# A two-layer attention and feed-forward kernel on 8 cores: own rotation sums on VectorE, quarters and slots' sums over two banks, weights rounded late

## The chip, the cores and the metric

One Trainium2 chip; the kernel runs as one program on 8 cores, each on its own rows, with no exchange between them. The metric is the device time of the slowest core in microseconds (us). Engines: TensorE (PE in the profile; PEld are its weight loads), VectorE (DVE), ScalarE (ACT), GpSimd (POOL) and SyncE (SP, which only starts transfers).

## The reference

Two batches of 2048 tokens of 256 values. A layer norm, then two attention layers with residuals (16 query heads, 4 key heads of 16), then layer norm, residual, and a gated feed-forward part of 704 columns whose inputs and weights are rounded to 4 bits in blocks of 16.

```python
def global_latent_attn(x, wq, w_kv_down, w_k_up, w_v_up, wo):
    q = split_heads(x @ wq, H)
    latent = x @ w_kv_down
    k = split_heads(latent @ w_k_up, KVH)
    v = split_heads(latent @ w_v_up, KVH)
    q, k = (rope(q, BASE_G), rope(k, BASE_G))
    q, k = (qk_norm(q), qk_norm(k))
    ...
    return merge_heads(sdpa(q, k, v, causal)) @ wo
def local_gqa_attn(x, wq, wk, wv, wo):
    ...
    mask = (diff >= 0) & (diff < WIN)
    ...
x = x + global_latent_attn(rmsnorm(x, norm1_w), ...)
x = x + local_gqa_attn(rmsnorm(x, norm2_w), ...)

def fp4_quant_dequant(x):
    ...
    scale = jnp.max(jnp.abs(xb), axis=-1, keepdims=True) / 6.0
    ...
gate = fp4_linear(x, w_gate)
y = fp4_linear(x, w_up)
h = jax.nn.silu(gate) * y
return fp4_linear(h, w_down)

x = x + _layernorm(attn(_layernorm(x)))
x = x + _layernorm(ffn(_layernorm(x)))
```

## The kernel before

Each core owns two chunks of 256 tokens of one batch (block 0 early, block 1 late in the sequence), in four tiles of 128 tokens, and a fifth tile of the 64 tokens ahead of each chunk (the halo). Its own tiles are numbered 0 to 4 in the order in which they are worked on. Beside them it computes the keys and values of 14 tiles that lie before (the past): 8 that are always past for block 1 (fixed), and 6 in 3 slots, each of which is past for one of the two blocks, told by a flag.

The work in stages. **Opening:** the first layer's weights are folded on PE (`fold`), copied out of PSUM by ScalarE (`w1_copy`, L925 to L931, two copies) and VectorE (`take_w1`, L1107), then each own tile is projected (`qkv`, L583), copied (`qkv_copy`), rotated (`rotate_tile`, three products on VectorE, L519 and L522; then the sum on POOL, `rot_step`, L1488), normalised (`unit_q` on VectorE, `unit_k` on POOL) and turned on PE (`turn`), and its turned keys are copied twice (`k_copies`). **Global attention:** 48 bursts. A burst is one piece of scores on PE (`scores`, L623), two exponentials on ScalarE (`exps`, a half each) and one sum over values on PE (`sums`, L725). Bursts 0 to 7 are among own tiles, 8 to 19 the slots (flex), 20 to 27 the halos, then fixed ones and the local ones of layer two, up to burst 51. The sums of several bursts gather in one PSUM bank (bank 6, a chain; there are 20), which VectorE then takes (`take_own`, `take_past`, `take_late`) before the next chain may open: `acc_free` counts the takes. **Layer two:** its five items go through `wo`, `join`, `turn_x1`, `qkv2`, `rotate2`, `turn2` between the bursts. The last, item 4, must be done before burst 50. **Feed-forward weights:** eight chunks, each rounded in 6 steps on VectorE (`round_weights`, lines 219 to 229, through `fp4_step`), scaled on POOL (`scale_weights`) and turned on VectorE (`turn_weights`); `centre_down` follows the last. **Feed-forward tiles:** for each of four tiles `output`, `x2`, two normalisations, `z`, its rounding, `turn_z`, the gate and up products in quarters (`gate_up`, L859; tiles 0 and 1 in four single quarters in bank 7, tiles 2 and 3 in pairs), `gate` on ScalarE and `hid_step` on VectorE, `round_h`, `dequantise_h`, `turn_h`, `down_` (L895) and `y`, the result. `keep_busy` (L556) issues products that nobody reads; `busy` does so in the last stage.

The order on each engine is fixed: every step has a planned time in the table `PLAN`, and an engine issues its steps sorted by it. An engine works strictly in that order, and a step that waits holds all behind it.

```python
def planned(*steps):
    todo = [(PLAN[name][n], step, n) for name, step, count in steps for n in range(count)]
    for _, step, n in sorted(todo, key=lambda x: x[0]):
        step(n)
```

Bank 7 is shared by many steps of layer two and the feed-forward part, in the order of the list `SHARED`: `shared_bank` makes each wait until the one before it in the list was read.

## Time and profile before

| | us |
|---|---|
| median of 3 runs (lowest, highest) | 255.44 (254.09, 267.01) |
| the profiled execution | 254.36 |
| its span on the slowest core (0) | 252.8 |
| spans of the eight cores | 249.9 to 252.8 |
| busy on that core: PE, DVE, ACT, POOL | 213.8, 176.4, 152.2, 106.4 |

The span is from a core's first to its last instruction; 1.6 us of the profiled execution lie outside it. Times in the rows are us from the start of the span. The granted clock is 1.0 at 2.4 GHz and 0.5 at 1.2 GHz. A matrix product in 32 bits is two instructions in the trace.

### The profile page before, as it was taken

How to read it: one execution, taken by the hardware profiler on the slowest of the kernel's cores; microseconds unless marked ns; L12 is line 12 of the kernel's file. 1: busy time of each engine (PE TensorE's matmuls, PEld its weight loads, DVE VectorE, ACT ScalarE, POOL GpSimd, SP SyncE). 2: the span in 40 equal slices, each digit the busy share in tenths (PEclk: the TensorE clock that was granted, in tenths of full speed). 3: DMA queues.
4: the chain of work that ended last, by engine and by line, in shares of the span. 5: the costliest groups of instructions: out<-in, count | busy, mean ns of one | idle time of the engine just before them, and what ended most of it. 6: DMA issues, size and time to landing. Idle time of an engine off the chain costs nothing.

```text
span 252.8 us, 6246 instructions; the slowest of 8 cores (249.9 to 252.8 us)
## 1 busy us (share of the span) xinstructions
PE 213.8 (85%) x2030; PEld 122.0 (48%) x2030; DVE 176.4 (70%) x414; ACT 152.2 (60%) x279; POOL 106.4 (42%) x126
## 2 busy tenths in 40 slices
PE   6698789999876878999999899988997846989773
PEld 5456545646332334665543355443464333667552
DVE  3337888775999877789896854555676777458850
ACT  2118446885666776777898657988656626144331
POOL 3058562573899660355486102111321181423710
PEclk9959999999999999999999999999999999799998
DMA  5999203700000000000000000000000000000001
GB/s 121 269 331 307 80 0 117 241 1 3 0 3 0 3 1 4 0 5 0 3 3 3 0 4 3 0 3 1 3 0 1 3 1 0 0 23 0 1 23 41
DMA packets 4783, 10.10 MB, mean 40 GB/s; under 512 B 464, under 2 KB 2448, under 8 KB 4624
## 3 DMA queue, kind: packets, MB, share of 16 engines
q1 hardware_dynamic: 4336, 9.19, 11.8%
q10 hardware_dynamic: 416, 0.52, 0.9%
q8 instruction: 17, 0.28, 0.4%
q14 instruction: 14, 0.11, 0.1%
HBM read 9.18 MB, written 0.52 MB: 38 GB/s over the span
## 4 chain that ended last, share of the span: by engine, by line
PE 51%; issue 13%; DVE 12%; ACT 12%; POOL 6%; DMA 3%; SPq 1%; ACTq 1%; DVEq 1%; POOLq 0%
PE PS L655 16%; PE PS L723 11%; PE PS L904 5%; PE PS L873 5%; ACT probs L982 5%; PE PS L590 3%; DMA xb<-in_xb 3%; PE PS L820 2%; POOL ARENA L237 2%; PE PS L800 2%; PE PS L611 2%; PE PS L846 2%; POOL x L1486 2%; ACT ARENA L1041 1%; DVE SH L1212 1%
## 5 line engine op out<-in xcount | busy, mean ns | idle before, releaser
L982 ACT ACTIVATE probs<-PS 128x1024 f32<-128x1024 f32 (+1 forms) x104 | 97.3, 987 | 32.9 <-PE PS L655 32.4
L723 PE MATMUL PS<-probs,vals 128*32 128x512 f32 (+3 forms) x496 | 55.1, 532 | 6.1 <-DVE SB L1212 3.7
L237 POOL TENSOR_TENSOR ARENA<-ARENA 128x544 f32<-128x544 f32 (+3 forms) x30 | 38.1, 1269 | 48.3 <-DVE ARENA L229 46.0
L873 PE MATMUL PS<-ffT,ARENA 128*128 128x352 f32 x64 | 21.5, 470 | 3.9 <-DVE ARENA L1397 3.3
L655 PE MATMUL PS<-q,kpast 32*128 32x256 f32 (+1 forms) x384 | 23.0, 360 | 1.6 <-ACT probs L982 1.2
L723 PEld LDWEIGHTS PS<-probs,vals 128*32 128x32 f32 (+1 forms) x496 | 11.2, 107 | 24.4 <-issue 22.6
L655 PEld LDWEIGHTS PS<-q,kpast 32*128 32x128 f32 x384 | 16.0, 184 | 12.1 <-issue 11.9
L655 PE MATMUL PS<-qsel,kpast 32*128 32x256 f32 (+1 forms) x288 | 17.3, 360 | 2.8 <-ACT probs L982 2.7
L655 PEld LDWEIGHTS PS<-qsel,kpast 32*128 32x128 f32 x288 | 12.0, 184 | 14.3 <-issue 14.2
L559 PE MATMUL PS<-averages 128*128 128x128 f32 x114 | 16.5, 298 | 1.4 <-POOL eps L1460 1.4
L238 POOL TENSOR_TENSOR ARENA<-ARENA 128x544 f32<-128x544 f32 (+3 forms) x15 | 16.6, 1108 | 2.1
L873 PEld LDWEIGHTS PS<-ffT,ARENA 128*128 128x128 f32 x64 | 11.3, 189 | 12.0 <-issue 7.3
L559 PEld LDWEIGHTS PS<-averages 128*128 128x128 f32 x114 | 15.4, 211 | 2.8 <-issue 2.2
L904 PE MATMUL PS<-ffT,ARENA 128*128 128x256 f32 (+1 forms) x48 | 13.8, 436 | 2.3 <-ACT ARENA L1080 2.3
L225 DVE SCALAR_TENSOR_TENSOR ARENA<-ARENA 128x544 f32<-128x544 f32 (+3 forms) x17 | 13.6, 799 | 0.9
L219 DVE TENSOR_REDUCE ARENA<-ARENA 128x34 f32<-128x544 f32 (+3 forms) x17 | 11.0, 645 | 3.1 <-PE PS L611 2.3
L904 PEld LDWEIGHTS PS<-ffT,ARENA 128*128 128x128 f32 (+1 forms) x48 | 9.5, 213 | 5.6 <-issue 4.3
L1060 ACT ACTIVATE ARENA<-PS 128x176 f32<-128x176 f32 (+1 forms) x12 | 4.4, 363 | 12.7 <-PE PS L873 12.7
L1541 POOL TENSOR_SCALAR small<-small 128x1 f32<-128x1 f32 x5 | 1.0, 204 | 26.0 <-ACT unit L987 25.9
L590 PE MATMUL PS<-w,ARENA 128*128 128x384 f32 x20 | 9.4, 644 | 2.8 <-DVE w L1109 2.8
L1547 POOL TENSOR_TENSOR rot<-rot,rot_s 128x320 f32<-128x320 f32 x5 | 4.3, 862 | 16.6 <-DVE rot_s L522 16.6
L519 DVE TENSOR_TENSOR rot<-qkv_s,rope 128x320 f32<-128x320 f32 x10 | 4.9, 490 | 7.7 <-ACT qkv_s L935 4.1
(153 smaller groups left out, 378.8 us busy)
## 6 DMA issues: line engine op xcount, KB each, us to landing
ARENA<-in_xkT SPq DMA_DIRECT2D x3, 512.0 KB, 11.3
ARENA<-in_xk SPq DMA_DIRECT2D x3, 512.0 KB, 12.0
ARENA<-in_w_gu SPq DMA_DIRECT2D x1, 1408.0 KB, 8.1
ARENA<-in_w_dn SPq DMA_DIRECT2D x1, 768.0 KB, 9.9
xb<-in_xb SPq DMA_DIRECT2D x1, 640.0 KB, 7.4
out<-xb SPq DMA_DIRECT2D x4, 128.0 KB, 1.7
w<-in_l_wqkv SPq DMA_DIRECT2D x1, 384.0 KB, 12.4
w<-in_g_wq ACTq DMA_DIRECT2D x1, 256.0 KB, 3.9
```

The source lines that it names most:

```text
L219: return v.tensor_reduce(s[:, 0, 0:nb], blocks(src), AXIS_X, ALU.max, apply_absolute_value=True)
L225: return v.scalar_tensor_tensor(out=blocks(x), in0=blocks(src), scalar=PRED, in1=s[:, 2, 0:nb].unsqueeze(2).to_broadcast([P, nb, FB]), op0 ...
L237: return eng.tensor_tensor(x, m, x, ALU.subtract)
L238: return eng.tensor_tensor(blocks(dst), blocks(x), s[:, 1, 0:nb].unsqueeze(2).to_broadcast([P, nb, FB]), ALU.mult)
L559: pe.matmul(PS[:, bank, 0:P], averages[:], averages[:], start=True, stop=True)
L590: last = pe.matmul(PS[:, QKV_BANK[i], 0:QKVC], xbT[:, i, k, :], w1[:, k, :], start=(k == 0), stop=(k == DC - 1))
L611: last = pe.matmul(PS[:, PAST_BANK, P * j:P * j + P], xkT[:, k, P * (lo + j):P * (lo + j + 1)], w1[:, k, D:QKVC], start=(k == 0), stop=(k ...
L655: mm = lambda dst, lhs, rhs, start, stop=True: pe.matmul(dst, lhs, rhs, start=start, stop=stop, skip_group_check=True)
L723: return pe.matmul(dst, lhs, rhs, start=start, stop=stop, skip_group_check=True)
L873: last = pe.matmul(PS[:, bank, 0:2 * QUARTER], zT[i % 2][:, k, :], wgu[:, k, 2 * QUARTER * q:2 * QUARTER * (q + 1)], start=(k == 0), stop= ...
L904: last = pe.matmul(PS[:, DOWN_BANK[i], 0:D], fhT[i % 2][0:fw, k, :], wdn[0:fw, k, :], start=(k == 0), stop=(k == len(FC) - 1))
L982: act.activation(probs[:, n % PBUFS, 2 * side:2 * side + 2, 0:w], PS[:, b:b + 2, 0:w], ACT.Exp, scale=SCALE).then_inc(exp_done, 1)
```

## The change

- **Rotation.** The sum of a tile's rotated parts goes from POOL to VectorE, right behind the three products (after a wait for them).
- **Two banks for sums.** The second chain of each slot gathers in bank 7 in place of bank 6 (`SUM_BANK`). A chain waits only until the last chain of its own bank was taken; in bank 7 it waits for the copies of all past keys as well. Layer two's first `wo` waits until the sums in bank 7 were taken.
- **First feed-forward tile.** Its quarters alternate between banks 7 and 5. Those in bank 5 wait for the exponentials of burst 47 and for the bank's last reader in place of `SHARED`.
- **Weights.** Chunks 0 to 3 are rounded where they were. Chunks 4 to 7 start at 116 in the plan (before 92.86), and are turned at 130, 134, 145 and 154 (before 111, 124, 132 and 138); `centre_down` stands at 156 (before 139).
- **Idle products.** The groups of `busy` go from 6 (30 products) to 18 (60). Four groups in the opening get smaller or go (8 to 5, 5 to 4, 4 and 2 to none).
- **Order.** All planned times are new. `take_w1` stands ahead of the statistics of the own tiles.

```diff
-    moments=(9.37, 10.6, 12.19, 26.28, 28.59, 30.17, 31.76, 32.99, 35.19, 37.05),
-    take_w1=(11.81,),
+    take_w1=(8.35,),
+    moments=(9.44, 10.67, 13.62, 27.78, 29.47, 31.04, 33.26, 35.12, 41.24, 42.48),
...
+SUM_BANK = [7 if c in range(len(OWN_CHAINS) + 1, len(OWN_CHAINS) + 2 * SLOTS, 2) else 6 for c in range(len(CHAINS))]
+
+
+def bank_free(burst):
+
+    c = chain_of(burst)
+    return max([n + 1 for n in range(c) if SUM_BANK[n] == SUM_BANK[c]], default=0)
+
...
-GATES = [(i, [q], [7]) for i in range(2) for q in range(4)] + [(2, [0, 1], [4, 5]), (2, [2, 3], [4, 5]), (3, [0, 1], [0, 1]), (3, [2, 3], [2, 3])]
+
+GATES = [(0, [q], [7 if q % 2 == 0 else 5]) for q in range(4)] + [(1, [q], [7]) for q in range(4)] + [(2, [0, 1], [4, 5]), (2, [2, 3], [4, 5]), (3, [0, 1], [0, 1]), (3, [2, 3], [2, 3])]
...
-SHARED = [("kv", 0), ("kv", 1), ("kv", 2), ("turn_past", 0), ("turn_past", 1), ("kv", 3), ("turn_past", 2), ("turn_past", 3), ("wo", 0),
-          ("wo", 1), ("turn_x1", 0), ("turn_x1", 1), ("qkv2", 0), ("turn2", 0), ("qkv2", 1), ("wo", 2), ("turn_x1", 2), ("qkv2", 2),
-          ("turn2", 1), ("turn2", 2), ("wo", 3), ("turn_x1", 3), ("qkv2", 3), ("output", 0), ("turn2", 3), ("output", 1), ("turn_z", 0),
-          ("gate_up", 0), ("turn_z", 1), ("gate_up", 1), ("gate_up", 2), ("gate_up", 3), ("gate_up", 4), ("gate_up", 5), ("gate_up", 6),
-          ("gate_up", 7), ("turn_h", 0), ("turn_h", 1), ("down", 0), ("turn_h", 2), ("turn_h", 3), ("down", 1)]
-
-
-
-BUSY = [(8, 19), (3, 20), (6, 20), (2, 20), (7, 20), (4, 20)]
+SHARED = [("kv", 0), ("kv", 1), ("kv", 2), ("turn_past", 0), ("kv", 3), ("turn_past", 1), ("turn_past", 2), ("turn_past", 3), ("wo", 0),
+          ("wo", 1), ("turn_x1", 0), ("turn_x1", 1), ("qkv2", 0), ("qkv2", 1), ("turn2", 0), ("wo", 2), ("turn_x1", 2), ("qkv2", 2),
+          ("turn2", 1), ("turn2", 2), ("wo", 3), ("output", 0), ("turn_x1", 3), ("qkv2", 3), ("output", 1), ("turn2", 3), ("turn_z", 0),
+          ("gate_up", 0), ("turn_z", 1), ("gate_up", 2), ("gate_up", 4), ("gate_up", 5), ("gate_up", 6), ("gate_up", 7), ("turn_h", 0),
+          ("turn_h", 1), ("down", 0), ("turn_h", 2), ("turn_h", 3), ("down", 1)]
+
+
+
+BUSY = [(4, 19), (8, 19), (2, 19), (2, 19), (5, 20), (2, 20), (2, 20), (2, 20), (2, 20), (2, 20), (6, 20), (2, 20), (2, 20), (8, 20),
+        (4, 20), (2, 20), (3, 20), (2, 20)]
...
-        acc = PS[:, 6, :]
+        def acc_of(burst):
+            return PS[:, SUM_BANK[chain_of(burst)], :]
...
             def qkv(i):
                 if i == 0:
-                    keep_busy(2, 4)
...
-                        keep_busy(8, 6)
+                        keep_busy(5, 6)
...
@@ -636,7 +651,6 @@
                     tiles = own_tile(1, o) + 1
                     if n == 1:
                         pe.wait_ge(own1["qkv_out"], 5)
-                        keep_busy(4, 4)
...
                 n = AT["halo", 0, o, 0] if kind == "halo1" else AT[SUMS[m]]
                 if m == 0:
-                    keep_busy(5, 6)
+                    keep_busy(4, 6)
...
                 if m == 0:
                     pe.wait_ge(ones_done, 2)
-                    pe.wait_ge(own1["k_out"], 2 * 2)
 
                 if SUMS[m] in OPENING:
-                    after(pe, acc_free, chain_of(SUMS[m]))
+                    after(pe, acc_free, bank_free(SUMS[m]))
+                    if SUM_BANK[chain_of(SUMS[m])] == PAST_BANK:
+                        pe.wait_ge(past["k_out"], 2 * len(GROUPS))
+                acc = acc_of(SUMS[m])
...
                     pe.wait_ge(mix_own[blk][o], 2)
                 if n == 0:
                     pe.wait_ge(late_in, 64)
+                    pe.wait_ge(acc_free, max(c + 1 for c in range(len(CHAINS)) if SUM_BANK[c] == MID_BANK[0]))
...
                 elif i == 2:
                     pe.wait_ge(exp_done, 2 * LAST_GLOBAL + 2)
+                    pe.wait_ge(f["hid_done"], gates(0))
...
                 pe.wait_ge(f["zT_out"], i + 1)
                 if i < 2:
                     pe.wait_ge(w_turned, -(-WT * D // WCHUNK))
-                    shared_bank("gate_up", m)
+                    if banks == [7]:
+                        shared_bank("gate_up", m)
+                    else:
+                        pe.wait_ge(exp_done, 2 * LAST_GLOBAL + 2)
+                        after(pe, f["hid_done"], m - 1 if m > 1 else 0)
...
@@ -1129,6 +1151,8 @@
                 if i == 0:
                     v.wait_ge(rope1_in, 16)
                 rotate(v, rot[:, i:i + 1, :], rot_s[:, i:i + 1, :], qkv_s[:, i:i + 1, 0:QKC], rope1[:, i:i + 1, :, :], QKH, own1["rot_parts"])
+                v.wait_ge(own1["rot_parts"], 3 * (i + 1))
+                v.tensor_tensor(rot[:, i, :], rot[:, i, :], rot_s[:, i, :], ALU.add).then_inc(own1["rot_done"], 1)
...
                 v.wait_ge(pv_mm, summed(CHAINS[n]))
+                acc = acc_of(CHAINS[n])
...
                 count = len(OWN_CHAINS) + n + 1
                 v.wait_ge(pv_mm, summed(PAST_CHAINS[n]))
+
+                v.wait_ge(acc_free, count - 1)
+                acc = acc_of(PAST_CHAINS[n])
...
                 v.wait_ge(pv_mm, summed(LATE_CHAINS[n]))
+                acc = acc_of(LATE_CHAINS[n])
...
-            def rot_step(i):
-                pool.wait_ge(own1["rot_parts"], 3 * (i + 1))
-                pool.tensor_tensor(rot[:, i, :], rot[:, i, :], rot_s[:, i, :], ALU.add).then_inc(own1["rot_done"], 1)
-
...
             planned(("clear", clear, 1), ("ones", ones, 2), ("token_factor", token_factor, 5), ("residual", residual, BT),
-                    ("rot", rot_step, BT), ("unit_k", unit_k, BT), ("values", values, BT), ("past_rot", past_rot, 4), ("past_unit", past_unit, 4),
+                    ("unit_k", unit_k, BT), ("values", values, BT), ("past_rot", past_rot, 4), ("past_unit", past_unit, 4),
```

VectorE's row in the opening, from behind the folding to the first rotation, before (`w<-PS` is the copy of the folded weights, BN_STATS the statistics, `rot` and `rot_s` the parts of the rotation):

```order
L1118 BN_STATS stats<-xb 128x6 x2
L1121 BN_AGGR mv<-stats 128x2 x2
L1118 BN_STATS stats<-xb 128x6 x2
L1121 BN_AGGR mv<-stats 128x2 x2
L1109 COPY w<-PS 128x256
L1118 BN_STATS stats<-xb 128x6
L1121 BN_AGGR mv<-stats 128x2
L1124 TENSOR_SCALAR small<-mv 128x5
L519 TENSOR_TENSOR rot<-qkv_s,rope 128x320
L522 TENSOR_TENSOR rot_s<-qkv_s,rope 128x160 x2
```

and now:

```order
L1131 COPY w<-PS 128x256
L1140 BN_STATS stats<-xb 128x6 x2
L1143 BN_AGGR mv<-stats 128x2 x2
L1140 BN_STATS stats<-xb 128x6 x2
L1143 BN_AGGR mv<-stats 128x2 x2
L535 TENSOR_TENSOR rot<-qkv_s,rope 128x320
L538 TENSOR_TENSOR rot_s<-qkv_s,rope 128x160 x2
L1155 TENSOR_TENSOR rot<-rot,rot_s 128x320
L1140 BN_STATS stats<-xb 128x6
L1143 BN_AGGR mv<-stats 128x2
```

The copy of the weights moved from behind four statistics to the front, the last statistics behind the first rotation, and each rotation has its sum behind it.

PE's row around item 4 of layer two, before (`wo,mix` to a 256-wide result is `wo` or `output`, 128x352 a quarter, `w,x1T` is `qkv2`, `averages` are idle products, `first,unit` is `turn2`, `packed` opens burst 50's scores):

```order
L800 MATMUL PS<-wo,mix 128x256 x2
L856 MATMUL PS<-first,ARENA 128x128 x2
L723 MATMUL PS<-probs,vals 32x4x64 x4
L809 MATMUL PS<-first,x 128x128 x2
L873 MATMUL PS<-ffT,ARENA 128x352 x2
L820 MATMUL PS<-w,x1T 128x384 x2
L846 MATMUL PS<-wo,mix 128x256 x2
L873 MATMUL PS<-ffT,ARENA 128x352 x2
L559 MATMUL PS<-averages 128x128 x8
L832 MATMUL PS<-first,unit 128x128 x3
L873 MATMUL PS<-ffT,ARENA 128x352 x2
L655 MATMUL PS<-packed 128x4x64 x8
```

and now:

```order
L874 MATMUL PS<-first,ARENA 128x128 x2
L817 MATMUL PS<-wo,mix 128x256 x2
L895 MATMUL PS<-ffT,ARENA 128x352 x2
L826 MATMUL PS<-first,x 128x128 x2
L895 MATMUL PS<-ffT,ARENA 128x352 x2
L737 MATMUL PS<-probs,vals 32x4x64 x4
L837 MATMUL PS<-w,x1T 128x384 x2
L895 MATMUL PS<-ffT,ARENA 128x352 x2
L575 MATMUL PS<-averages 128x128 x4
L864 MATMUL PS<-wo,mix 128x256 x2
L575 MATMUL PS<-averages 128x128 x8
L849 MATMUL PS<-first,unit 128x128 x3
```

Between `wo` and `qkv2` two quarters now stand where one stood. Behind `qkv2` there are two up to burst 50, as before. The fifth stands further ahead, before burst 49's scores.

## Rows read from the trace of the kernel before

**Rows 1.** Spans and mean granted clock of two cores.

```profile
core 0: 252.8 us, clock 0.976
...
core 4: 250.0 us, clock 0.993
```

**Rows 2.** Core 0 by stage: stretch, length, busy us of PE, PEld, DVE, ACT, POOL, clock, DMA.

```profile
12.00:30.00 18.00, 15.34 (x79) 10.19 (x79) 12.20 (x40) 8.49 (x24) 12.08 (x17) 0.81 0.82 262
...
60.00:80.00 20.00, 16.47 (x176) 6.77 (x168) 18.75 (x31) 13.55 (x17) 16.49 (x16) 1.00 0.00 1
...
120.00:140.00 20.00, 19.68 (x198) 9.32 (x194) 16.02 (x37) 17.24 (x26) 13.11 (x14) 1.00 0.01 2
...
200.00:210.00 10.00, 6.41 (x29) 3.87 (x30) 7.34 (x17) 2.71 (x9) 6.96 (x6) 1.00 0.00 1
```

**Rows 3.** Core 0, timeline of the opening: start, length, engine, line, operation, idle before.

```profile
9.89 0.37 ACT L928 COPY w<-PS 128x256 f32<-128x256 f32 x1 [0.27 <-PE PS L580]
...
10.65 0.75 DVE L1118 BATCH_NORM_STATS2 stats<-xb 128x6 f32<-128x256 f32 x2 [4.72 <-DMA xb<-in_xb]
...
12.53 0.42 DVE L1109 COPY w<-PS 128x256 f32<-128x256 f32 x1
...
13.21 9.43 PE L590 MATMUL PS<-w,ARENA 128*128 128x384 f32 x20 [2.77 <-DVE w L1109]
...
16.20 0.48 ACT L935 COPY qkv_s<-PS 128x384 f32<-128x384 f32 x1 [5.93 <-PE PS L590]
...
16.85 0.49 DVE L519 TENSOR_TENSOR rot<-qkv_s,rope 128x320 f32<-128x320 f32 x1 [3.00 <-ACT qkv_s L935]
...
18.00 0.86 POOL L1490 TENSOR_TENSOR rot<-rot,rot_s 128x320 f32<-128x320 f32 x1 [0.18 <-DVE rot_s L522]
...
25.53 1.12 DVE L1145 TENSOR_SCALAR kown<-PS,first 128x128 f32<-128x128 f32 x4
...
34.37 1.94 ACT L982 ACTIVATE probs<-PS 128x1024 f32<-128x1024 f32 x2 [3.57 <-PE PS L655]
```

**Rows 4.** Core 0, one stretch of the idle time before the projections, columns as above.

```profile
12.00:13.00 1.00, 0.00 (x0) 0.00 (x0) 0.98 (x5) 0.00 (x0) 0.00 (x0) 0.50 0.95 300
```

**Rows 5.** Core 4, timeline of the opening.

```profile
12.00 0.37 ACT L928 COPY w<-PS 128x256 f32<-128x256 f32 x1 [0.27 <-PE PS L580]
...
12.91 6.69 PE L590 MATMUL PS<-w,ARENA 128*128 128x384 f32 x20 [0.36 <-DVE w L1109]
...
31.86 1.94 ACT L982 ACTIVATE probs<-PS 128x1024 f32<-128x1024 f32 x2 [3.57 <-PE PS L655]
```

**Rows 6.** Core 0, a line of the waits, and PE's timeline in the slots' bursts.

```profile
PE PS L723 <- DVE SB L1212: 3.7, 4, 1.1
...
74.80 1.15 PE L655 MATMUL PS<-qsel,kpast 32*128 32x256 f32 x16 [0.57 <-ACT probs L982]
...
78.08 1.15 PE L655 MATMUL PS<-qsel,kpast 32*128 32x256 f32 x16
...
80.78 1.15 PE L655 MATMUL PS<-qsel,kpast 32*128 32x256 f32 x16 [0.57 <-ACT probs L982]
```

**Rows 7.** Core 0, timeline of the end.

```profile
188.70 1.95 PE L559 MATMUL PS<-averages 128*128 128x128 f32 x16
...
200.22 1.42 PE L873 MATMUL PS<-ffT,ARENA 128*128 128x352 f32 x4 [0.41 <-DVE ARENA L1397]
...
222.66 0.48 DVE L1417 SCALAR_TENSOR_TENSOR xb<-PS,ARENA,xb 128x256 f32<-128x256 f32 x1 [4.56 <-ACT ARENA L1045]
```

**Rows 8.** Core 0, two down-projections in the chain of waits: start, length.

```profile
216.58 4.72 PE PS L904 x12
...
234.89 3.04 PE PS L904 x12
```

**Rows 9.** Core 0, one step of the weights' rounding (ns min/median/max), and VectorE from 121.2 to 165.6.

```profile
L221 DVE TENSOR_SCALAR ARENA<-ARENA x8: 140/723/1123, 64.3 to 128.9; 128x34 f32<-128x34 f32 x8
...
sum 44.40, PE 42.81 PEld 20.03 DVE 30.04 ACT 35.55 POOL 14.77; mean PE 21.41 PEld 10.01 DVE 15.02 ACT 17.77 POOL 7.38
```

More of the change, by code:

```diff
@@ L166 @@
[L166 to L175 removed]
+    centring=(3.18, 4.42),
@@ new lines @@
+    fold=(3.54, 8.18),
+    ones=(5.3, 8.0),
+    fold_copy=(6.34,),
+    w1_copy=(8.35, 8.77),
+    take_w1=(8.35,),
+    qkv=(8.9, 10.36, 11.67, 12.96, 14.27),
+    moments=(9.44, 10.67, 13.62, 27.78, 29.47, 31.04, 33.26, 35.12, 41.24, 42.48),
+    qkv_copy=(10.53, 11.84, 13.13, 14.44, 16.15),
+    square=(11.23, 12.54, 13.83, 15.14, 16.85),
+    rotate=(11.88, 15.16, 17.33, 20.69, 23.84),
+    token_factor=(14.46, 30.85, 32.7, 36.51, 43.86),
+    lengths=(14.65, 19.68, 20.18, 23.33, 27.27),
```

197 lines of the change are left out of this document (94 added, 103 removed).

## The prediction

> **What bounds it now.** I read the spans of the cores, then the busy times by stage, then the timeline of the opening on the slowest core and on core 4, then the waits, and last the timeline of the end. The spans [rows 1] run from 249.9 to 252.8 us, core 0 the slowest. By stage [rows 2] no engine binds throughout: from 12 to 30 us PE works 15.34 of 18 us, but at a granted clock of 0.81; from 60 to 80 VectorE is the full one (18.75 of 20); from 120 to 140 PE is (19.68 of 20); from 200 on everybody waits for somebody (PE 6.41 of 10). So a change can gain in the opening and in the end by shorter chains, in the middle only by less PE work or fewer waits of PE.
>
> The opening on core 0 [rows 3]: ScalarE has its last copy of the folded weights out at 10.26 us (9.89 + 0.37). The third copy is VectorE's. It stands behind four statistics that wait for the xb load until 10.65, and runs at 12.53. PE, idle since 10.44, starts the first projection at 13.21, and by then the clock has gone to 0.50, and the mean from 12 to 30 is 0.81 [rows 2, 4]. So the first tile comes out at 16.20, three us after the start, and all ten products take 9.43 us. Core 4 [rows 5] gets its folded weights only at 12.37, but its clock is up: PE starts at 12.91, needs 6.69 us for the ten products, and burst 1's exponentials start at 31.86, against 34.37 on core 0 [rows 3]. Its span is 2.8 us shorter than core 0's, so a lead won in the opening is carried through to the end almost whole.
>
> **The opening, changed.** The weights' copy moves ahead of the statistics; two idle products ahead of the projections go; each rotation's sum (POOL, 0.86 us a tile, between VectorE's last product and both normalisations [rows 3]) becomes a fourth VectorE operation. VectorE has no such operation of 320 columns with two plain inputs; the nearest row is its own product of 320 columns, 0.49 us. Bounds: 0.42 (256 columns, [rows 3]) to 0.86 (POOL's). I take 0.49, with 0.1 for the wait between. Added: 5 x 0.59 = 3.0 us on VectorE; removed: 4.3 us of POOL and two hand-overs a tile.
>
> I walk VectorE, which is full here. Core 4, with weights at 12.37 as before: projection at 12.45, the first tile 1.34 us later (a fifth of 6.69), copied out by 14.5. A rotation so far is 1.0 us (16.85 to shortly ahead of POOL's sum at 18.00), now 1.6; two statistics are 0.75, so the last one with its reckoning is taken as 0.8; a tile's lengths or queries are taken as 0.45 (256 columns copied: 0.42); a tile's two key copies are 0.56 (1.12 for four). In the new order: rotation 0 to 16.1; statistics, lengths 0: 17.4; rotation 1, queries 0, rotation 2: 21.0; keys 0, lengths 1 and 2, rotation 3, queries 1 and 2, lengths 3, rotation 4, queries 3, keys 1 and 2: 28.7, with 0.1 lost at some waits. PE then needs 1.1 us for burst 1, and ScalarE starts on it at 29.9, against 31.86: a gain of 2.0 on that core. On core 0 the weights are ready at 10.26, PE has been idle for half a us only, the first copy stands at 12.1, and the same walk, begun at 12.5 after the statistics, ends 1.9 us earlier: 28.0, a gain of 6.3. The slowest core afterwards is one of the late kind, so what counts is 34.37 to 29.9: **4.4 us**. Bounds: 6.3 if all cores were like core 0, 2 if the late kind came to start as late as core 0 does now.
>
> **The slots' sums over two banks.** Bank 6 alone makes PE wait for VectorE's taking of each finished sum: 3.7 us over 4 waits [rows 6]. What they are worth is read from the bursts: after an undisturbed sum the scores follow each other 2.7 us apart (78.08 to 80.78: scores, exponential of the first half, scores), after a waiting one 3.3 (74.80 to 78.08) [rows 6]. The 2.7 is ScalarE's and PE's loop and stays. I count 0.6 for three waits, 0.7 for a later one, and 0.2 for smaller ones: **2.7 us**. Bounds: 0.5 (VectorE, at 18.75 of 20, is late two chains later as well) and 3.7. Bank 7 may be used only once all past keys are copied; these copies stand on the full VectorE, and I leave that within the lower bound.
>
> **The first feed-forward tile's quarters over banks 7 and 5.** A quarter is 1.42 us of PE [rows 7]. The second now goes ahead of burst 49's scores, in a stretch where PE is nearly full: **-1.4**. Then the chain that item 4 walks, from the last fixed sum to burst 50's scores, gets more in its way: one quarter on PE (1.4), that quarter's gate on ScalarE, its products and the tile's first rounding steps on VectorE. The last two have no row here; nearest is the quarter itself, and a quarter's gate and products kept pace with it, so I take 1.2 each. 1.4 + 1.2 + 1.2 = **-3.8**, bounds -2 (the parts side by side) and -5.5. After that it pays: no quarter stands between the last two sums any more (200.22, 1.42 long, [rows 7]): **+1.5**. And the first tile's result is ready earlier. Before, VectorE stood idle for 4.56 us ahead of it [rows 7], with two rounding steps of the last tile queued behind, because its down-projection ran 4.72 us, at the granted 0.5 clock, against 3.04 later [rows 8]. With the result early and products ahead of each step, 1.7 us of clock and some 1.3 of queueing go: **+3.0**, bounds 0.7 (core 0's lead over the others there) and 4.6.
>
> **Idle products.** Six groups (30 products) become eighteen (60). Eight take 1.95 us [rows 7], so one is 0.24 and the thirty new ones 7.3 us of PE. From 200 to 210 us PE is busy 6.41 of 10 [rows 2]; they stand in front of steps that wait for VectorE or ScalarE, and that idle time hides them. A group of two costs at most 0.5 us where this cover is gone. I count nothing; the bound of the last term holds it.
>
> **Weights rounded late.** The same 24 steps and four turns; none is added. From 121.2 to 165.6 us VectorE was busy for 30.0 of 44.4 us [rows 9]. What comes in from ahead of 121 is 16 of 24 steps and one turn, some 11 us: 41 of 44. It fits, barely, and the cover that it had is gone. Also, a step's price isn't fixed: the step on 34 values took between 140 and 1123 ns [rows 9], the long ones with POOL at work on the previous chunk; four chunks cost up to 1.5 us more each so. I take **-1.0**, bounds 0 and -6.
> The Trainium skill (SBUF — State Buffer, "Who interferes with whom") says that VectorE and GpSimd hold a shared port pair by an exclusive lock, and the one that comes second is blocked for the whole instruction. By that rule, the trace agrees: 140 ns grew to 1123. It speaks against this change as well, since the rounding now meets POOL's work of layer two, and by it the -1.0 would be nearer to -6. Against that the sum taken off POOL leaves the pair alone in the opening.
>
> **Sum.** 4.4 + 2.7 - 1.4 - 3.8 + 1.5 + 3.0 - 1.0 = 5.4 us less. The profiled execution took 254.36 us (span 252.8 and 1.6 outside); that gives **249.0 us**. The profiled run was 1.1 us under the median shown (255.44, of 254.09 to 267.01) and close to the lowest; I add nothing for that, since the median of three holds one run far above the other two. 249.0 is 2.5% under 255.44 and 2.1% under the profiled run.
>
> **Rivals.**
> A. *VectorE swallows the lead.* It is the full engine before 30 us, from 60 to 86 and now from 126 to 160; whatever PE wins, it then waits for VectorE. For it [rows 2, 9]. Against it: core 4's lead came through all these stretches. The opening's 4.4 shrinks to 2.4 and the banks' gain to 1.0: 254.4 - 1.7 = 252.7.
> B. *The opening does more.* All cores behave as core 0 walks, 6.3 instead of 4.4, and the chain of item 4 costs 2: 245.3. Against it: core 4's weights come at 12.37 for reasons ahead of the change.
> C. *The change doesn't hold its clock.* The low clock stays in the opening on some core (PE is as idle ahead of 6 us as before): 2.9 of the 4.4 go, 251.9.
> D. *Slower: late weights block tile 0.* Place: VectorE between the last past sum and tile 0's z. The four chunks at their contended price (+6) on top of 41 us make 47 in a stretch of 44, and the last turn and the centring of the down weights (3.6 us) now stand between tile 0's residual and its z. If all of it lies on the path, tile 0's quarters start 6 + 3.6 us later, and the end's 3.0 doesn't come: 254.4 - 7.1 (opening and banks) + 9.6 + 5.2 (quarter and item chain) - 1.5 = 260.6. It decides from about 5 us of lateness at z on. For it [rows 9]. Against it: only tile 0's result hangs on z, and PE has attention work until then.
>
> **Chances.** Forecast 0.46 (alone 246.5 to 252), A 0.22, B 0.10, C 0.12, D 0.10. Faster than 250.3 (2% under the median, about what a measurement of this kernel can tell from no change): three quarters of the forecast, all of B, a little of A and C: 0.50. Slower, over 260.5: 0.10 with a mishap of the same kind counted in. Within: 0.40. The range goes from 1.3 under B's 245.3 to 256.5, between A and D; it leaves out most of D and the outer edges of A and B. All but D lies under 256.5.
>
> **What would show it.** Right: the first projection within 0.7 us of the last folded copy on all cores, no clock of 0.50 between 12 and 18 us; burst 1's exponentials near 28 to 30; scores of the slots 2.7 apart throughout; scores 50 some 17.5 us behind 49; no idle VectorE over 2 us ahead of the first result; the down-projections all near 3.04. Wrong: PE waits for VectorE at the slots' sums or at scores 2 to 8; z of tile 0 more than 5 us later relative to burst 44 than now; the item chain over 5.5 us longer.

## The result, and the profile after

The changed kernel takes 247.68 us (median of 4 runs, 247.53 to 248.44), the one before 254.89 beside it; the ratio is 0.9746, 95% interval 0.9716 to 0.9775. The forecast was 249.0 us. The profiled execution took 248.44 us, 5.9 under the profiled one of before. A second set of six runs (the first experiment below) gave 0.9761 [0.9731, 0.9791].

In some runs of most kernels here (4 of 11 of the kernel before in one set, all six of fill_fold) some cores showed a mean granted clock of 0.88 and took about 15 us more, so medians of spans and of stretches are over the cores at 0.95 or more, called undisturbed below, and run times and ratios, fill_fold's apart, are of runs without such a core.

The spans of two cores after, to be read against [rows 1]:

```profile
core 0: 246.7 us, clock 0.997
core 1: 243.3 us, clock 0.996
```

Core 0 by stage after, the stretches of [rows 2]:

```profile
12.00:30.00 18.00, 14.20 (x84) 8.87 (x83) 14.56 (x45) 10.17 (x25) 6.81 (x12) 1.00 0.77 254
60.00:80.00 20.00, 16.83 (x192) 7.92 (x192) 19.25 (x28) 14.07 (x17) 17.42 (x15) 1.00 0.01 2
120.00:140.00 20.00, 18.22 (x186) 8.08 (x178) 16.64 (x32) 14.60 (x22) 12.34 (x12) 1.00 0.00 1
200.00:210.00 10.00, 7.83 (x48) 6.07 (x45) 8.85 (x22) 2.89 (x9) 2.42 (x4) 1.00 0.00 0
```

The clock from 12 to 30 us is 1.00 instead of 0.81, and VectorE is fuller in all four stretches. The opening on core 0 after, beside [rows 3]:

```profile
8.55 3.78 PE L590 MATMUL PS<-w,x1T 128*128 128x256 f32 x8
...
12.44 0.42 DVE L1131 COPY w<-PS 128x256 f32<-128x256 f32 x1 [6.02 <-PE PS L590]
...
13.43 0.37 ACT L950 COPY w<-PS 128x256 f32<-128x256 f32 x1 [0.63 <-PE PS L596]
...
14.05 6.69 PE L605 MATMUL PS<-w,ARENA 128*128 128x384 f32 x20 [0.71 <-ACT w L950]
...
17.41 0.49 DVE L1155 TENSOR_TENSOR rot<-rot,rot_s 128x320 f32<-128x320 f32 x1
...
31.97 1.94 ACT L1004 ACTIVATE probs<-PS 128x1024 f32<-128x1024 f32 x2 [0.26 <-PE PS L669]
```

and on core 1:

```profile
7.24 1.99 PE L590 MATMUL PS<-w,x1T 128*128 128x256 f32 x8
...
9.97 0.37 ACT L950 COPY w<-PS 128x256 f32<-128x256 f32 x1 [0.27 <-PE PS L596]
...
10.59 6.69 PE L605 MATMUL PS<-w,ARENA 128*128 128x384 f32 x20 [0.71 <-ACT w L950]
...
28.52 1.94 ACT L1004 ACTIVATE probs<-PS 128x1024 f32<-128x1024 f32 x2 [0.26 <-PE PS L669]
```

Both start the projections 0.62 us after the last folded copy begins, with VectorE's copy no longer last, and ten products take 6.69 us on both. All of the 3.45 us between the cores is older than that: the folding itself (L590) took 3.78 us on core 0 and 1.99 on core 1, the same eight products at half the pace. That this is the low clock is inferred here, since the rows of the clock read 1.00 on both cores during the folding. On core 5 of the kernel before they do show it, with 3.53 us for the eight products:

```profile
7.60:11.10 3.50, 3.50 (x10) 2.34 (x9) 0.78 (x3) 0.36 (x1) 0.00 (x0) 0.54 0.87 250
```

The two kinds of core have changed places. Before, the cores that folded early were behind the others (core 0: copy at 9.89, burst 1 at 34.37, [rows 3]), because they waited for VectorE and lost the clock meanwhile; now they lead.

The slots' bursts after (core 0, PE's timeline, beside [rows 6]) and the end (the chain of waits, and the first result, beside [rows 7, 8]):

```profile
71.09 1.15 PE L669 MATMUL PS<-qsel,kpast 32*128 32x256 f32 x16 [0.56 <-ACT probs L1004]
73.79 1.15 PE L669 MATMUL PS<-qsel,kpast 32*128 32x256 f32 x16 [0.56 <-ACT probs L1004]
76.48 1.15 PE L669 MATMUL PS<-qsel,kpast 32*128 32x256 f32 x16 [0.56 <-ACT probs L1004]
```

```profile
211.28 2.80 PE PS L926 x12
223.27 2.79 PE PS L926 x12
```

```profile
215.43 0.48 DVE L1446 SCALAR_TENSOR_TENSOR xb<-PS,ARENA,xb 128x256 f32<-128x256 f32 x1 [0.51 <-ACT ARENA L1067]
```

Scores are 2.7 apart, no PE wait for VectorE's takes is left there, the first down-projection takes 2.80 us instead of 4.72, and the first result comes at 215.43 instead of 222.66.

Since the cores start apart and then run in step, the change is best read as lengths of stretches, the median over the cores of one profiled run each (begin of the named step to begin of the next; burst n stands for its exponentials; computed from the timelines, columns named by the experiments below):

```
stretch, us                before  changed  one_bank  rot_pool  w1_late  one_gate_bank  w_early  busy_six  a_no_late
ScalarE's last folded copy
  to 1st projection's copy  4.63     2.24     2.24      2.24     4.29       2.24         2.24     2.24      2.24
that copy to burst 1       17.33    16.30    16.32     15.86    16.34      16.43        16.54    16.52     16.34
burst 1 to 11              35.85    35.01    35.01     35.00    35.01      35.01        35.12    35.16     35.01
burst 11 to 20             25.68    24.36    25.68     24.46    24.40      24.46        24.35    24.46     24.34
burst 28 to 36             23.31    23.87    23.87     23.86    23.87      23.87        29.63    23.86     22.94
burst 36 to 49             37.13    38.62    38.71     38.71    38.61      43.06        38.61    38.61     38.70
burst 49 to 50             14.76    16.93    16.89     16.89    16.94      20.89        16.90    16.88     16.90
burst 51 to last tile's x2  9.44     7.78     8.03      7.77     7.77       7.77         7.77     8.19      7.77
x2 to the last result      41.75    38.07    38.08     38.44    38.07      38.06        38.07    39.39     38.09
```

A stretch that an edit doesn't touch repeats to about 0.1 us where the granted clock is the same, so each experiment is read in its own stretch first. The second profile of the changed kernel (after_again) shows the exception: 16.58, 35.30 and 8.26 in the second, the third and the eighth row. Its granted clock on core 0 was 0.81 from 18.6 to 33 us, against 1.00 in the first profile; and burst 51 to the last tile's x2 takes 7.8 us on some cores and 8.3 or more on others in both, with more of the longer kind in the second. So 0.3 us in the second and third row, and 0.5 in the eighth, say nothing by themselves.

### The profile page after: what moved, and what is told of

Same layout as the page of the kernel before. It is cut to its first block, busy times and chain, and to the rows that moved or that the text cites. A ratio compares the mean times of both kernels' runs of the same rounds, so it can differ in the third digit from the quotient of the medians.

```text
span 246.7 us, 6352 instructions; the slowest of 8 cores (243.3 to 246.7 us)
## 1 busy us (share of the span) xinstructions
PE 215.9 (87%) x2070; PEld 125.7 (51%) x2070; DVE 182.5 (74%) x419; ACT 152.9 (62%) x279; POOL 102.0 (41%) x121
## 4 chain that ended last, share of the span: by engine, by line
PE 59%; DVE 15%; issue 11%; ACT 11%; DMA 1%; DVEq 1%; ACTq 0%
PE PS L669 20%; PE PS L737 11%; ACT probs L1004 7%; PE PS L895 6%; PE PS L926 3%; PE PS L837 3%; PE PS L626 3%; PE PS L605 2%; PE PS L817 2%; PE PS L864 2%; PE PS L575 2%; PE PS L590 2%; DVE rot_s L538 1%; DMA first<-in_first 1%; DVE ARENA L223 1%
## 5 line engine op out<-in xcount | busy, mean ns | idle before, releaser
L1004 ACT ACTIVATE probs<-PS 128x1024 f32<-128x1024 f32 (+1 forms) x104 | 97.4, 988 | 30.6 <-PE PS L669 29.0
L239 POOL TENSOR_TENSOR ARENA<-ARENA 128x544 f32<-128x544 f32 (+3 forms) x30 | 38.8, 1292 | 42.4 <-DVE ARENA L231 40.2
L575 PE MATMUL PS<-averages 128*128 128x128 f32 x154 | 22.9, 294 | 1.4 <-POOL eps L1489 1.4
L575 PEld LDWEIGHTS PS<-averages 128*128 128x128 f32 x154 | 21.0, 206 | 4.0 <-issue 3.0
L240 POOL TENSOR_TENSOR ARENA<-ARENA 128x544 f32<-128x544 f32 (+3 forms) x15 | 16.5, 1103 | 2.1
L926 PE MATMUL PS<-ffT,ARENA 128*128 128x256 f32 (+1 forms) x48 | 12.0, 389 | 0.3 <-ACT ARENA L1102 0.3
L669 PE MATMUL PS<-packed 64*128 64x256 bf16 (+1 forms) x84 | 7.1, 276 | 4.7 <-ACT probs L1004 4.2
L230 DVE TENSOR_SCALAR ARENA<-ARENA 128x544 uint32<-128x544 uint32 (+3 forms) x17 | 10.3, 603 | 0.9
L669 PE MATMUL PS<-q,kown 32*128 32x256 f32 (+2 forms) x192 | 9.8, 375 | 0.8 <-DVE kown L1169 0.8
```

The source lines that it names most:

```text
L230: return v.tensor_scalar(m.bitcast(U32), x.bitcast(U32), 0x7F800000, None, ALU.bitwise_and)
L239: return eng.tensor_tensor(x, m, x, ALU.subtract)
L240: return eng.tensor_tensor(blocks(dst), blocks(x), s[:, 1, 0:nb].unsqueeze(2).to_broadcast([P, nb, FB]), ALU.mult)
L575: pe.matmul(PS[:, bank, 0:P], averages[:], averages[:], start=True, stop=True)
L669: mm = lambda dst, lhs, rhs, start, stop=True: pe.matmul(dst, lhs, rhs, start=start, stop=stop, skip_group_check=True)
L926: last = pe.matmul(PS[:, DOWN_BANK[i], 0:D], fhT[i % 2][0:fw, k, :], wdn[0:fw, k, :], start=(k == 0), stop=(k == len(FC) - 1))
```

## The experiments

The runs were taken in four sets; kernels of one set share their runs of the kernel before.

```
kernel          ratio to before [95%]        median span of cores, this / before in its set
after_again     0.9761 [0.9731, 0.9791]      245.25 / 251.3
one_bank        0.9795 [0.9754, 0.9836]      246.35 / 251.2
rot_pool        0.9769 [0.9708, 0.9830]      245.3  / 251.2
w1_late         0.9813 [0.9752, 0.9874]      247.1  / 251.2
fill_fold       1.0343 [1.0290, 1.0396]      244.15 / 251.2
one_gate_bank   1.0089 [1.0055, 1.0123]      253.45 / 251.3
w_early         1.0009 [0.9980, 1.0038]      250.4  / 251.3
busy_six        0.9833 [0.9797, 0.9870]      246.45 / 251.3
a_no_late       0.9698 [0.9660, 0.9736]      243.95 / 251.0
b_no_late       0.9966 [0.9937, 0.9994]      250.25 / 251.0
tuned           0.9758 [0.9715, 0.9801]      245.2  / 251.0
b_w1            none (see there)             250.05 / 250.7
```

**after_again**, the changed kernel once more.

> The changed kernel as it is, beside the three others of this call, so that they are compared over many cores: median span over the cores at the full clock 245.0 to 245.6 us, run 247.5 to 248.5. No theory hangs on it.

Median span 245.25 and a median run of 248.39 us, both as expected; single runs went from 247.55 to 249.27.

**w1_late**, one part undone.

```diff
-    take_w1=(8.35,),
+    take_w1=(11.0,),
```

> The changed kernel with VectorE's copy of the folded weights behind the statistics of the first tiles again; all else as changed. Theory (this copy was what let the first projection start at once): on the cores whose folding ends at 9.2 (1, 5, 6, 7) the first projection starts 2 to 3 us later and again at the low clock, their exponentials of the second burst begin 2.5 to 5 us later; the cores whose folding ends at 11 to 12 (0, 2, 4) lose 0.5 to 2 us, so that the slowest core takes 248.5 to 250.5. Rival (the folding of the slowest core decides, and the copy's place is free there): no core beyond 247.0 in its span, run 247.5 to 248.2.

Median span 247.1, 1.9 over the changed kernel; the two runs that compare took 249.82 and 250.19. Core 1, timeline, then PE's clock in two stretches:

```profile
9.03 0.71 PE L580 MATMUL PS<-ARENA 64*128 64x128 f32 x4
...
12.27 0.42 DVE L1115 COPY w<-PS 128x256 f32<-128x256 f32 x1
...
12.95 7.45 PE L589 MATMUL PS<-w,ARENA 128*128 128x384 f32 x18 [3.21 <-DVE w L1115]
```

```profile
12.00:13.00 1.00, 0.05 (x1) 0.08 (x1) 0.67 (x4) 0.00 (x0) 0.00 (x0) 0.68 1.03 302
13.00:16.00 3.00, 3.00 (x5) 1.69 (x6) 0.00 (x0) 0.06 (x1) 0.00 (x0) 0.54 1.02 323
```

PE is idle 3.2 us for VectorE's copy, the clock goes to 0.54, and burst 1 comes at 32.29 on this core (28.52 on core 1 after), and at 34.26 on core 3, nearly the 34.37 of the kernel before. Core 0, which folds late, has it at 30.88: there the start takes 2.47 us instead of 2.24, and on core 2, the other late one, 2.24 as in the changed kernel, less than the 0.5 to 2 that the theory gave. The theory holds for the early folders, and its size depends on the core's folding.

**b_w1**, the same part alone, on the kernel before.

```diff
-    take_w1=(11.81,),
+    take_w1=(9.365,),
```

> The kernel before with VectorE's copy of the folded weights ahead of the statistics of the first tiles; nothing else changed (four idle products stay between the folding and the first projection). Theory (this move is worth on the kernel before what taking it back cost on the changed one, 1.9 us, as it is the chain's own start): median over the cores, first projection's copy on ScalarE from 14.9 to 12.5 to 13.5 us and the second burst's exponentials from 32.3 to 29.8 to 30.9, run 251.6 to 253.0. Rival 1 (my forecast's size, with the rotation the other way: 4 us or more): run under 251. Rival 2 (the start is worth nothing on its own, since VectorE's later statistics take it back): second burst at 31.8 or later, run 253.4 to 254.6.

One run took 254.01 us, too few for a ratio; the undisturbed cores' median fell by 0.65 us. Core 0, timeline:

```profile
9.47 0.42 DVE L1096 COPY w<-PS 128x256 f32<-128x256 f32 x1 [3.33 <-PE PS L561]
...
10.72 3.14 PE L577 MATMUL PS<-w,ARENA 128*128 128x384 f32 x9
...
30.79 1.94 ACT L969 ACTIVATE probs<-PS 128x1024 f32<-128x1024 f32 x2 [3.58 <-PE PS L642]
```

This early folder has burst 1 at 30.79, where the four earliest folders of before (copy at 9.7 to 10.2) had it at 32.7 to 34.4; the late ones are where they were, at 31.5 to 32.2. The start is worth 1.9 to 3.6 us to the former and nothing to the latter. But the theory's numbers missed: burst 1 comes at 31.65 in the median of the four undisturbed cores, not at 29.8 to 30.9, and the single run lies in rival 2's range. That rival is half true. From the first projection's copy to burst 1 it is now 17.7 us on three of these cores and 18.45 on core 0, against 17.33 in the median of before, so 0.4 to 1.1 us of the start are lost again; the changed order doesn't lose them (16.30).

Two of the four cores also took 1.4 us more from burst 12 to 16, and so did three of the eight of b_no_late, below. PE's timeline on core 3, one of them:

```profile
74.92 1.66 PE L710 MATMUL PS<-probs,vals 128*32 128x512 f32 x8 [1.12 <-DVE SB L1199]
76.50 2.09 PE L642 MATMUL PS<-qsel,kpast 32*128 32x256 f32 x16
```

Behind a wait for VectorE's take in the one bank these products run slower, 1.66 and 2.09 us against 1.06 and 1.15 on core 0. So the single bank can cost a core more than the waits; the eight cores of one_bank don't show it.

**rot_pool**, the sums back on GpSimd.

```diff
-                v.wait_ge(own1["rot_parts"], 3 * (i + 1))
-                v.tensor_tensor(rot[:, i, :], rot[:, i, :], rot_s[:, i, :], ALU.add).then_inc(own1["rot_done"], 1)
...
+            def rot_step(i):
+                pool.wait_ge(own1["rot_parts"], 3 * (i + 1))
+                pool.tensor_tensor(rot[:, i, :], rot[:, i, :], rot_s[:, i, :], ALU.add).then_inc(own1["rot_done"], 1)
```

> The changed kernel with the own tiles' rotation summed on GpSimd again, each sum right behind its products; all else as changed. Theory (a hop between engines and a slower engine cost more than 0.49 us of VectorE per tile): from the first projection's copy to the second burst's exponentials 16.3 us become 17.0 to 17.5, and the run takes 248.3 to 248.9. Rival (VectorE is the full engine of the opening, so that what is taken off it comes back): 16.3 become 15.3 to 16.3, and the run takes 246.7 to 247.7.

First projection's copy to burst 1: 15.86 us, 0.44 less than with the sums on VectorE, at a granted clock of 1.00 in both. Core 0, timeline:

```profile
15.04 0.56 DVE L523 TENSOR_TENSOR rot_s<-qkv_s,rope 128x160 f32<-128x160 f32 x2
15.75 0.86 POOL L1502 TENSOR_TENSOR rot<-rot,rot_s 128x320 f32<-128x320 f32 x1 [10.65 <-DVE rot_s L523]
```

The rival holds in the opening: a sum costs 0.86 us there instead of 0.49, but on an engine with time (idle 10.65 us ahead of the first). That a run gains by it is not shown: the two runs that count took 248.69 and 249.08 us, above the rival's range, the last stretch was 0.37 longer (2.0 on two cores), and the ratio is the same within its interval.

**one_bank**.

```diff
-SUM_BANK = [7 if c in range(len(OWN_CHAINS) + 1, len(OWN_CHAINS) + 2 * SLOTS, 2) else 6 for c in range(len(CHAINS))]
+SUM_BANK = [6 for c in range(len(CHAINS))]
```

> The changed kernel with every chain of sums in one bank again; plan, quarters, opening and weights as changed. Theory (the second bank took VectorE's copy out of the loop of TensorE): the slots' scores go from 2.70 apart to 2.95 or more, TensorE waits for VectorE's takes about 1.1 us at a time again at some of them, the 28th burst's exponentials begin 1.5 to 2.5 us later, and the run takes 249.2 to 249.9 us (1.5 to 2.2 over the changed kernel's 247.7). Rival (the exponentials set the pace, so that the waits are covered): scores stay within 0.1 of 2.70 and the run takes 247.4 to 248.3.

Core 0, PE's timeline:

```profile
68.47 1.15 PE L653 MATMUL PS<-qsel,kpast 32*128 32x256 f32 x16 [0.57 <-ACT probs L988]
70.70 1.06 PE L721 MATMUL PS<-probs,vals 128*32 128x512 f32 x8 [1.08 <-DVE SB L1224]
71.70 1.15 PE L653 MATMUL PS<-qsel,kpast 32*128 32x256 f32 x16
...
74.40 1.15 PE L653 MATMUL PS<-qsel,kpast 32*128 32x256 f32 x16 [0.57 <-ACT probs L988]
76.30 1.06 PE L721 MATMUL PS<-probs,vals 128*32 128x512 f32 x8 [0.74 <-DVE SB L1224]
77.29 1.15 PE L653 MATMUL PS<-qsel,kpast 32*128 32x256 f32 x16
```

The waits are back, scores go 3.2, 2.7, 2.9 apart, and bursts 11 to 20 take 25.68 us, to the hundredth the figure of before, against 24.36. The second bank is worth 1.3 us there and 1.1 in the median span. The run times (249.07 to 249.78) fit the theory; up to burst 28 the stretches give 1.4, just under its 1.5.

**one_gate_bank**.

```diff
-GATES = [(0, [q], [7 if q % 2 == 0 else 5]) for q in range(4)] + ...
+GATES = [(0, [q], [7]) for q in range(4)] + ...
```

> The changed kernel with all quarters of the first feed-forward tile in one bank again, each behind VectorE's product of the one before, at the same places of the order; all else as changed. Theory (the second bank is what lets quarters stand back to back): TensorE waits about 2.4 us ahead of the second quarter (178 us) and 1 to 2 us ahead of the fourth, the 49th burst's exponentials begin 2 to 3 us later, and the run takes 249.5 to 251.5 us. Rival (the chain through VectorE and ScalarE is the longer one there): the waits are covered, the 50th burst's exponentials begin within 0.7 us of the changed kernel's 194.9, and the run takes 247.4 to 248.5.

It took 256.75 us (median), far outside both ranges; the median span is 8.2 us over the changed kernel's, more than the whole change brought. Core 3, PE's timeline:

```profile
174.86 1.45 PE L879 MATMUL PS<-ffT,ARENA 128*128 128x352 f32 x4 [2.64 <-DVE ARENA L1410]
...
184.46 1.42 PE L879 MATMUL PS<-ffT,ARENA 128*128 128x352 f32 x4 [2.11 <-DVE ARENA L1410]
```

PE waits where the theory said, but burst 49 comes 4.4 later and burst 50 four more: with two idle times of 2.64 and 2.11, PE also runs slower products between them (a group of sums at 177.84 takes 1.88 us, 1.06 on the same core of the changed kernel). The theory's mechanism holds, but it gave less than half of the size. The new order of the quarters can't be had without the second bank.

**w_early**, the second half of the weights' work (24 roundings, four scalings, four turns, and the centring of the down weights) at the times of before less 2.2 us, in the changed order.

```diff
-    round_weights=(..., 116.05, 117.8, 120.58, ... 144.52, 148.73),
+    round_weights=(..., 90.66, 92.23, 92.63, ... 127.29, 130.74),
-    scale_weights=(..., 125.13, 129.32, 139.03, 149.98),
+    scale_weights=(..., 101.97, 113.24, 124.78, 131.59),
```

> The changed kernel with the second half of the weights' rounding, scaling and turning, and the centring of the down weights, at their early times of the kernel before less 2.2 us; all else as changed. Theory of the prediction (late rounding costs 1.0 us in the middle): from the 20th to the 49th burst's exponentials 86.6 us become 85.6, and the run takes 246.5 to 247.3. Rival 1 (GpSimd and VectorE share the load either way): within 0.3 us of the changed kernel. Rival 2 (rounding between the slots' sums holds VectorE back where the items' first products stand): 95 to 122 us becomes 0.5 to 1.5 us longer and the run takes 248.2 to 249.5.

None of the three: 5.2 us more in the median span, all of it between bursts 28 and 36 (29.63 against 23.87). Core 3, GpSimd's timeline, of w_early and of the changed kernel:

```profile
112.03 2.84 POOL L223 TENSOR_TENSOR ARENA<-ARENA 128x544 f32<-128x544 f32 x2 [2.41 <-DVE ARENA L215]
115.02 1.11 POOL L224 TENSOR_TENSOR ARENA<-ARENA 128x544 f32<-128x544 f32 x1
116.09 1.34 POOL L1556 TENSOR_TENSOR rot<-rot,rot_s 128x320 f32<-128x320 f32 x1
```

```profile
109.87 0.87 POOL L1572 TENSOR_TENSOR rot<-rot,rot_s 128x320 f32<-128x320 f32 x1 [2.47 <-DVE rot_s L538]
```

and PE's behind it in w_early:

```profile
118.14 0.52 PE L833 MATMUL PS<-first,unit 128*128 128x128 f32 x3 [3.20 <-DVE unit L525]
118.59 2.08 PE L653 MATMUL PS<-q,kpast 32*128 32x256 f32 x16
120.59 1.77 PE L721 MATMUL PS<-probs,vals 128*32 128x512 f32 x8
```

A chunk is 4.1 us on GpSimd without a break, and ahead of it GpSimd stands idle 2.41 us for VectorE's rounding step. Here both come ahead of item 1's rotation sum, which runs at 116.09 instead of 109.87; the turn of that item stands in PE's order ahead of the next scores, so PE waits 3.20 us and then runs at about half its pace. My expectation went by VectorE's load alone; the queue that decided was GpSimd's.

**a_no_late** and **b_no_late**: the changed kernel and the one before, both leaving out the rounding and scaling of chunks 4 to 7.

```diff
+                if m >= 4:
+                    return
...
-                v.wait_ge(w_done, m + 1)
+                v.wait_ge(w_done, min(m + 1, 4))
```

> The changed kernel without the rounding and scaling of the second half of the gate and up weights (chunks 4 to 7 are used as they are; their turning stays). Theory of the prediction (late rounding costs 1.0 us where it now stands, in waits of the 28th to 49th burst and in contention): from the 28th to the 49th burst's exponentials 62.5 us become 61.3 to 61.7, and the run takes 246.4 to 247.2. Rival 1 (it costs nothing there, the other engines set the pace): 62.4 to 62.6, run 247.5 to 248.4. Rival 2 (it costs more than was counted): below 60.5, run under 246.

> The kernel before without the same rounding and scaling (chunks 4 to 7 used as they are; their turning stays), to see what the early place cost. Theory (my forecast counted no cost at the early place but what the slots' takes show): from the 12th to the 36th burst's exponentials 70.1 us become 69.5 or more, run 253.3 to 254.5. Rival (the early place cost as much as the late one or more; moving the weights a few microseconds within the changed order had cost 5): below 69, and the run takes 251.5 to 253.

After: 0.93 us less from burst 28 to 36, 1.3 in the median span (1.0 if each is taken against the kernel before of its own set), runs of 246.34 to 246.47: the theory's 1.0, all in one stretch. Before: 0.5 us less from burst 24 to 28, on every core (11.89 to 11.40 in the median), nothing from 28 to 36, and 0.75 in the median span. From burst 12 to 36 that makes 69.6 instead of 70.1, in the theory's range, while the runs, mostly near 252.9, lie in the rival's. So the same work costs 0.5 to 0.75 us where it was and 0.9 to 1.3 where it is now. The move itself is a cost of some 0.4 us, within the intervals of both; the late place pays by what w_early shows.

**busy_six**, the six groups of idle products again (30 products; the changed kernel has 60, where the expectation counts 24 and 56), at places of the new order.

```diff
-BUSY = [(4, 19), (8, 19), (2, 19), (2, 19), (5, 20), ... 18 groups]
+BUSY = [(8, 19), (3, 20), (6, 20), (2, 20), (7, 20), (4, 20)]
```

> The changed kernel with the six groups of idle products that the kernel before had from 190 us on (24 products) in place of eighteen (56 products). My forecast counted them at nothing: then the run takes 247.3 to 248.4. Rival 1 (without them TensorE falls to the low clock between 190 and 215 us): the granted clock shows 0.50 there on most cores, and the run takes 249.2 to 251. Rival 2 (the products themselves hold back real ones): from the 49th burst's exponentials to the last result 0.5 to 1 us shorter, run 246.7 to 247.2.

Core 0 by stretch, busy_six, then the changed kernel in the same set:

```profile
200.00:210.00 10.00, 7.78 (x23) 4.96 (x24) 8.24 (x21) 2.90 (x9) 2.07 (x3) 0.66 0.00 0
235.00:245.00 10.00, 5.50 (x18) 3.96 (x18) 3.34 (x8) 2.80 (x10) 0.65 (x1) 0.83 0.04 13
```

```profile
200.00:210.00 10.00, 9.72 (x47) 7.74 (x48) 8.26 (x20) 2.89 (x9) 2.08 (x3) 0.83 0.00 0
235.00:245.00 10.00, 5.46 (x32) 4.27 (x32) 3.55 (x8) 2.73 (x10) 0.26 (x1) 1.00 0.05 18
```

Rival 1: 1.7 us in the run and 1.2 in the median span, with 1.3 behind the last tile's x2. The 8.19 up to that x2 lies within what the changed kernel itself shows (7.78 and 8.26). The added idle products are a part of the change that pays.

**fill_fold**.

```diff
                     pe.wait_ge(cleared, 1)
-                    keep_busy(8, 4)
+                    keep_busy(12, 4)
```

> The changed kernel with 12 idle products instead of 8 ahead of the folding, so that they end near 6.1 us instead of 5.2 and TensorE stands idle 0.1 to 0.6 us instead of 1.1 to 1.5 before the first fold product. Theory (the low clock of the folding on cores 0, 2, 3 and 4 comes from that idle time, and it alone makes those cores the slow ones): the eight products of the centred weights take 1.99 us on all cores (3.78 on core 0 before), all spans lie within 1 us of 243.5, and the run takes 244.5 to 246.0. Rival (the cores differ because their first data arrive at different times, or the clock falls whatever is run): at least two cores stay near 246 and the run takes 247.2 to 248.4.

Core 2, PE's timeline:

```profile
2.61 3.22 PE L559 MATMUL PS<-averages 128*128 128x128 f32 x19
6.35 1.05 PE L569 MATMUL PS<-x1T,ARENA 128*64 128x256 f32 x4 [0.52 <-DVE x1T L1111]
7.33 1.99 PE L574 MATMUL PS<-w,x1T 128*128 128x256 f32 x8
```

The folding took 1.99 us on all eight cores, against 1.99 on nine and 2.67 to 3.78 on seven of the sixteen cores of the two profiled runs of the changed kernel. The four undisturbed cores of the profiled run had burst 1 at 28.85, and the fourteen of all six runs a median span of 244.15, 1.1 under the changed kernel's. But no run of six was free of cores at 0.88, and its time was 263.0 to 264.1. So the theory holds for the opening, and the time is worse: the ratio of 1.0343 is of runs that all had such cores, and says nothing of the opening. Whether the four products cause the low clock of whole cores or it fell so in these six runs, one set can't tell; in the same set rot_pool had such cores in four runs of six and w1_late in six of eight, without these products.

**tuned**, my attempt at a better one: rotation on GpSimd, and idle products where PE still stood.

```diff
-BUSY = [..., (2, 20), (3, 20), (2, 20)]
+BUSY = [..., (6, 20, 6), (3, 20, 6), (2, 20, 6), (3, 19, 5), (4, 19, 5)]
```

> The changed kernel with the rotation summed on GpSimd and with 11 more idle products where TensorE still stood idle (3 ahead of the 51st burst's scores, 4 behind the last sums, 4 more ahead of the last tile's first turns). Theory (the opening gives 0.43, and the clock stays full from 195 to 210 and from 235 on): granted clock 1.00 in both stretches on at least six cores, from the 51st burst's exponentials to the last result 46.1 us become 45.2 to 45.6, and the run takes 246.3 to 247.2. Rival (the products hold back real ones, or the clock falls all the same): 46.0 or more, run 247.4 to 248.5.

Core 0 by stretch:

```profile
200.00:210.00 10.00, 9.08 (x52) 7.22 (x51) 7.01 (x18) 4.62 (x14) 3.38 (x4) 1.00 0.00 0
235.00:245.00 10.00, 3.86 (x20) 2.95 (x20) 1.54 (x4) 1.45 (x5) 0.00 (x0) 0.95 0.08 26
```

(The third number of a group is its bank, the last two groups stand ahead of burst 51's scores and behind the last sums.) The clock is full (the 0.95 is of a stretch that reaches 1.5 us past this core's end), and burst 51 to the last result takes 46.17 to 46.22 us on every core: rival. The changed kernel takes 45.8 on eight of its sixteen profiled cores and 46.45 on the other eight. The longer kind, 0.6 us more, is missing in tuned; but no core of rot_pool has it either, without these products, so that they take it away is not shown. And 0.35 comes on top of the shorter kind everywhere: in tuned and rot_pool alike VectorE stands idle 0.52 us instead of 0.17 ahead of its last rescaling. Why, the profile doesn't show; all that the two have in common against the changed kernel is the rotation's place. No version here that does the whole work is shown to beat the changed kernel.

## Why the prediction came out right, and which terms did not

The time, 247.68, is 1.3 under the 249.0 given and inside the range; the direction was the likeliest one. By its own terms, with stretches from the table above:

- **Opening, 4.4 predicted.** Start and rotation together: 4.63 to 2.24 and 17.33 to 16.30, 3.4 us in the median of the cores; for the core that comes to burst 1 last 34.37 to 31.97, 2.4 (30.79 in the second profile, 3.6). The start is the copy's place (w1_late, and b_w1 on its early folder). What failed is the half on the rotation: moved to VectorE it costs 0.44 us. The 1.0 us that its stretch gained in spite of that is left to the new order of the steps, which no run undid. Burst 1 came at 30.6 to 32.0 on the late kind, where my walk had 29.9, and at 28.4 to 28.8 on the early kind, where it had 28.0. The late folding, which I took as given "for reasons ahead of the change", is PE at half its pace (fill_fold).
- **Banks, 2.7 predicted: 1.3.** The waits were the right ones and all went (one_bank); the term was mis-sized. I added waits outside bursts 11 to 20, which are covered (the other stretches don't change in one_bank).
- **Second quarter ahead of burst 49, -1.4 predicted: -1.5** (37.13 to 38.62).
- **Item 4's chain, -3.8 predicted: -2.2** (14.76 to 16.93, 17.5 given for the distance of the scores). That the parts lie side by side, as the bound of 2 had it, fits the size; no run took them apart. The sign given for it, 17.5, also left room for only 2.7 of the 3.8.
- **No quarter between the last sums, +1.5 predicted: +1.7** (+1.2 in the second profile).
- **First result earlier, +3.0 predicted: +3.7**, of it 1.3 by the added idle products, which I counted at nothing and only allowed for in this term's clock. Without them the clock falls to 0.66 (busy_six).
- **Late weights, -1.0 predicted: about -0.4 for the move** (0.93 us at the new place against 0.5 at the old one; in the stretch from 28 to 36 alone, 23.31 to 23.87, other steps moved as well). Rival D fell: tile 0's z comes 1.9 us ahead of burst 44 instead of 0.2 behind it, on core 0. The Trainium skill (SBUF — State Buffer, "Who interferes with whom") says that the second to come to the shared port pair is blocked for the whole instruction. The prediction said that by it the term would be nearer to -6. No run here tests the rule itself, but that size fell: a_no_late takes all of these steps away and gains 0.9 in its stretch. What w_early lost is a queue's order, a wait of 3.20 us on a step behind a 4.1 us chunk.
- **Not in the sum:** bursts 1 to 11 are 0.84 shorter (0.55 in the second profile). Nothing that I undid gives it back; the order of the past keys' steps is what I suspect, and no run tried it.

So the gains of the opening (1 to 2 us) and of the banks (1.4) were put too high, and so were the costs of the item chain (1.6) and of the weights (0.6), while the gains at the end (0.7) and up to burst 11 (0.8) were put too low or at nothing. These errors about cancel: the sum is nearer than its terms, and that is luck. Rivals A and C fell too: VectorE did not swallow the lead (the stretches behind burst 1 are the same whether it comes early or late), and no core shows the 0.50 clock behind the folded copies (the second profile has 0.81 there, as said). One sign of being right failed: burst 1 was to come near 28 to 30, and the late kind came at 30.6 to 32.0. B is half true: only the early folders start as it said.

## What to carry to other kernels

Where cores start apart and run in step, read a change as lengths of stretches between the same two steps, core by core; at the same clock that repeats to 0.1 us where run times scatter by 1. Ask which kind of core is the slowest before and which will be afterwards: here a wait punished the cores that were early, and its removal left the others as the bound. Two edits of one reordering can't be priced apart: undoing a bank or a place in the new order cost 8.2 and 5.2 us, in the old order neither was missed, since an order is built on the waits that it may make; and look at every engine's queue for it, the nearly idle one too.
